# A two-layer transformer kernel: first two row tiles of the expert stage gathered without their gates, the first expert taken as fixed, and the work around the routing shared out anew

**Profile.** How to read it: one execution, slowest core, us unless ns; L and a number is a source line. 1 busy time by engine, 2 the same in 40 slices (tenths; PEclk the granted TensorE clock), 3 DMA queues, 4 the chain that set the end, 5 groups by cost and what they waited for, 6 DMA issues and landing times.

```text
span 696.1 us, 16094 instructions
## 1 busy us (share of the span) xinstructions
PE 543.5 (78%) x4919; PEld 378.0 (54%) x4919; DVE 440.4 (63%) x1605; ACT 403.7 (58%) x1051; POOL 322.9 (46%) x429
## 2 busy tenths in 40 slices
PE   5779999995128763899999998797876878759980
PEld 2224444454018752445554556586766767759980
DVE  5668989944753218578889949576644456323257
ACT  2158888862005542568998863275654466448853
POOL 3756577050015674723344074444565645564540
PEclk9999999999558995769999999899999999979995
DMA  6511440021001253373400010211111111111253
GB/s 190 157 37 43 134 117 3 2 46 21 0 7 42 41 98 122 97 206 101 131 2 1 2 47 16 47 44 42 44 49 44 49 34 43 44 42 33 96 172 101
DMA packets 54358, 44.34 MB, mean 64 GB/s; under 512 B 14867, under 2 KB 44835, under 8 KB 54150
## 3 DMA queue, kind: packets, MB, share of 16 engines
q1 hardware_dynamic: 47014, 31.71, 15.9%
q0 software_dynamic: 7264, 11.62, 6.8%
HBM read 29.86 MB, written 11.87 MB: 60 GB/s over the span
## 4 chain that ended last, share of the span: by engine, by line
PE 56%; DVE 15%; ACT 8%; issue 6%; another core or an unknown queue 6%; SPq 3%; DMA 3%; POOL 1%; ACTq 1%; DVEq 1%; POOLq 0%
PE bank L887 9%; PE bank L1298 8%; PE bank L1308 7%; PE bank L870 6%; PE bank L852 5%; PE bank L904 2%; PE bank L1254 2%; DVE passed L1907 2%; ACT queries L1621 2%; ACT prob L1435 2%; PE bank L1098 2%; DMA sum<-rt,idx_s 1%; PE bank L928 1%; DVE hit L2104 1%
## 5 line engine op out<-in xcount | busy, mean ns | idle before, releaser
L1725 DVE TENSOR_REDUCE mx<-bank 128x2 f32<-128x512 f32 x256 | 163.2, 685 | 36.6 <-PE bank L852 34.8
L1435 ACT ACTIVATE prob<-bank 128x512 f32<-128x512 f32 x256 | 142.1, 601 | 35.9 <-PE bank L870 31.2
L1621 ACT ACTIVATE queries<-bank,prob 128x128 f32<-128x128 f32 x316 | 90.7, 378 | 81.2 <-remote 40.3
L1298 PE MATMUL bank<-keys,prob 128*128 x632 | 92.5, 293 | 13.2 <-ACT keys L1604 11.8
L766 POOL DMA_INDIRECT prob<-xs,idx_g x64 | 61.8, 965 | 67.5 <-DVE idx_g L2109 25.3
L1308 PE MATMUL bank<-W,queries 128*128 x632 | 90.2, 288 | 2.7 <-DVE augs L2150 1.5
L1298 PEld LDWEIGHTS bank<-keys,prob 128*128 128x128 f32 x632 | 82.3, 203 | 18.1 <-issue 17.1
L775 POOL DMA_INDIRECT parts<-augs,idx_s x64 | 63.0, 984 | 46.9 <-DVE augs L2150 22.9
L1308 PEld LDWEIGHTS bank<-W,queries 128*128 128x128 f32 x632 | 81.0, 200 | 6.7 <-issue 4.5
L852 PE MATMUL bank<-keys,queries 32*128 32x256 f16 x512 | 78.1, 294 | 4.2 <-DVE mx L1725 2.0
L887 PE MATMUL bank<-prob,augs 128*32 128x256 f32 x1024 | 78.8, 393 | 0.0
(11 more groups left out here) (277 smaller groups left out, 1042.5 us busy)
## 6 DMA issues: line engine op xcount, KB each, us to landing
W<-in_w SPq DMA_DIRECT2D x48, 256.0 KB, 3.7
sum<-zero SPq DMA_DIRECT2D x3, 1024.0 KB, 9.4
xr<-XT SPq DMA_DIRECT2D x12, 128.0 KB, 2.1
xs<-X SPq DMA_DIRECT2D x2, 768.0 KB, 5.3
prob<-xs,idx_g POOLq DMA_INDIRECT x80
XB<-sum SPq DMA_DIRECT2D x1, 1024.0 KB, 5.1
Y<-sum SPq DMA_DIRECT2D x4, 256.0 KB
W<-sum SPq DMA_DIRECT2D x4, 256.0 KB, 5.5
```

The lines of the kernel that those rows point to most:

```text
L1298: last = nc.tensor.matmul(bank[2 + p % 2][:, P * f:P * f + P], wc[:, p % 4, P * f:P * f + P], xsT2[:, bass.ds(at, 1), :], start=True, stop ...
L1435: nc.scalar.activation(prob[:, v % 8, :, :], st_bank(b, v)[:, :], ACT.Exp, scale=SCALE).then_inc(exp_done, 1)
L1621: last = nc.scalar.activation(hid2[:, p % 4, f, :], bank[2 + p % 2][:, P * f:P * f + P], ACT.Gelu, bias=wc[:, p % 4, WB + f:WB + f + 1])
L1725: nc.vector.tensor_reduce(m_at, bank[S1B[u % 2]][:, :].rearrange("p (j k) -> p j k", j=2), AX.X, ALU.max).then_inc(s1_used, 1)
```

**Old kernel.**

| | before |
|---|---|
| median of 3 runs | 701.14 us (699.57 to 702.62) |
| profiled execution: its own time, its span | 697.85 us, 696.1 us |
| TensorE busy, share of the span | 543.5 us, 78% |
| VectorE busy | 440.4 us, 63% |
| ScalarE busy | 403.7 us, 58% |
| GpSimd busy | 322.9 us, 46% |
| mean granted TensorE clock | 0.902 |
| pair loop, first products L1298, 632 matmuls | 92.5 us |
| pair loop, second products L1308, 632 matmuls | 90.2 us |
| 64 gathers of row tiles, L766, GpSimd | 61.8 us |

**Computes.**

```python
x = L0_attn_x                                   # 8 x 256 tokens, width 128
x = _layernorm(x + _L0_attn_ref(x, ...))
x = _layernorm(x + _L0_ffn_ref(x, ...))         # 8 experts, each takes its top 256 tokens
x = _layernorm(x + _L1_attn_ref(x, ...))
x = _layernorm(x + _L1_ffn_ref(x, ...))         # 16 experts, each token takes its top 4

def _L1_ffn_ref(x, keys, w1, b1, w2, b2, rw, rb):
    E, TOP_K = (16, 4)
    diff = x[:, :, None, :] - keys
    dist2 = jnp.sum(diff * diff, axis=-1)
    logits = -dist2 + jnp.einsum('bld,ed->ble', x, rw) + rb
    topv, topi = jax.lax.top_k(logits, TOP_K)
    w = jax.nn.softmax(topv, axis=-1)
    hidden = jax.nn.gelu(jnp.einsum('bld,efd->blef', x, w1) + b1, approximate=False)
    exp_out = jnp.einsum('blef,edf->bled', hidden, w2) + b2
    sel = jnp.take_along_axis(exp_out, topi[..., None], axis=2)
    return jnp.sum(w[..., None] * sel, axis=2)
```

**Modification.**

- The normalised rows go to a second table in DRAM as well, `rows1`, without gates. Row tiles 0 and 1 are gathered from it as soon as their lists are there; their gates are gathered later from `xs1`, after row tiles 2 and 3, into two tiles of their own. So GpSimd issues 66 gathers in place of 64.
- Pair 0 is taken as row tile 0 with expert 0, without the registers.
- The sum and the reciprocal of the gates, and the gates themselves, are written around the first row list and not before the slot table.
- The inverse root of the last norm group of either layer is ScalarE's square root (with a table load before it and one after it) and VectorE's reciprocal; ScalarE, not VectorE, copies the last turned tiles. The clearing of the sums moves behind the router's exponentials.
- The choices of the first 10 tiles are written into `selz` by GpSimd, those of the last 6 by VectorE (before: 12 and 4, all by VectorE).
- Two copies into `RH` move to the start of the kernel, row indicator 3 behind the packing of the pairs, and the filler matmuls are set anew.

```diff
 # SyncE
+                if lay == 1:
+                    sp.dma_start(tiles(d["rows1"][0:P * EARLY, :]), X[:, at, :]).then_inc(rows_out, 16)
                 tail_normalised(sp, lay)
                 at = slice(EARLY, NT)
+                if lay == 1:
+                    sp.dma_start(tiles(d["rows1"][P * EARLY:TOK, :]), X[:, at, :]).then_inc(rows_out, 16)
 # GpSimd
+                if t < 2:
+                    nc.gpsimd.indirect_dma_start(xg[:, q, 0:P], None, d["rows1"],
+                                                 bass.IndirectOffsetOnAxis(idx_g[:, t:t + 1], 0)).then_inc(row_alone[t], 16)
+                    return
...
+            def gate_gather(t):
+
+                pool.sem_inc(slot_open)
+                nc.gpsimd.indirect_dma_start(xg_late[:, t, :], None, xs[1],
+                                             bass.IndirectOffsetOnAxis(idx_g[:, t:t + 1], 0)).then_inc(fetched[t], 16)
...
-                at, m = (slice(0, EARLY), slice(EARLY, NT))[n], (EARLY, NT - EARLY)[n]
-                pool.wait_ge(taken, (EARLY, NT)[n])
+                at, m = (slice(0, MARKED), slice(MARKED, NT))[n], (MARKED, NT - MARKED)[n]
+                pool.wait_ge(taken, (MARKED, NT)[n])
+                if n == 0:
+                    nc.gpsimd.tensor_scalar(selected[:, at, :], marked[:, at, 0:E1], TAKEN, None,
+                                            ALU.is_equal).then_inc(sel_ready, 1)
...
-                pool.wait_ge(xs_in[lay], 16 * 3)
...
-            for t in range(RING):
+            pool.wait_ge(rows_out, 16 * 2)
+            for t in range(2):
+                row_gather(t)
+            pool.wait_ge(xs_in[1], 16 * 3)
+            for t in range(2, 4):
+                row_gather(t)
+            for t in range(2):
+                gate_gather(t)
+            for t in range(4, RING):
                 row_gather(t)
 # TensorE
                     if t == 4:
+                        fill(8)
+                        row_turn(0)
+                        fill(3)
+                        pair_first(0, 0)
                         words = pair_tables(pe, pe_words)
-                    fill((7, 0, 4, 5, 12, 0)[t])
+                        expert = {0: pair_expert(pe, words, 0)}
+                    fill((7, 0, 2, 2, 0, 0)[t])
                     row_list_of(t)
                     if t == 1:
-                        fill(10)
+                        fill(12)
                         pair_experts()
-                fill(3)
-                for t in TURNS[-1]:
-                    row_turn(t)
-                fill(5)
-                expert = {}
                 for p in range(NPAIR + 2):
-                    if p < NPAIR:
+                    if 0 < p < NPAIR:
                         expert[p] = pair_expert(pe, words, p)
                         pair_first(expert[p], p)
-                    if p == 0:
-                        fill(5)
...
-                        fill((6, 4)[p], 7)
+                        fill(4, 7)
 # ScalarE
+                expert_copied(0, 0)
+                row_in(0)
                 words = pair_tables(act, act_words)
-                for p in range(3):
+                for p in range(1, 3):
                     expert_copied(pair_expert(act, words, p), p)
...
+            def last_norm(lay):
+
+                table_for(ACT.Sqrt, 1 + 2 * lay)
+                t0, t1 = norm_tiles(2)
+                act.wait_ge(var_ready, 7 * lay + 3)
+                nc.scalar.activation(rstd[:, t0:t1], mv[:, t0:t1, 1], ACT.Sqrt, bias=eps[:, 0:1]).then_inc(root_ready, 1)
+                table_for(ACT.Exp, 2 + 2 * lay)
+                t0, t1 = TURN[4]
+                act.wait_ge(turned, 5 * lay + 5)
+                nc.scalar.copy(XT[:, P * t0:P * t1], bank[M6][:, 0:P * (t1 - t0)]).then_inc(xt_ready, 1)
 # VectorE
                 if i == NB + 1 and u == 11:
                     tail_variance(lay, 2)
+                    if lay == 1:
+                        choice_taken(0, 3)
+                    tail_scale(lay, 2)
                     if lay == 0:
                         soft_scaled(0)
                     else:
-                        choice_taken(0, 8)
-                    tail_scale(lay, 2)
-                    if lay == 1:
-                        choice_taken(8, EARLY)
-                        choice_written(0)
-                    tail_evac(lay, 4)
+                        choice_taken(3, MARKED)
...
                 row_indicator(0)
                 row_indicator(1)
+                gates_summed()
                 row_listed(0)
+                gates_written()
...
-                for t in TURNS[-1]:
-                    row_owned(t)
...
-                    for t in TURNS[p]:
+                    for t in OWNED.get(p, []):
                         row_owned(t)
```

More of the change, by code:

```diff
@@ L46 @@
 XW = [P + E0 + 1, P + 2 * E1]
-EARLY = 12
+EARLY, MARKED = 12, 10
 TURN = [(0, 4), (4, 8), (8, 12), (12, 14), (14, 16)]
@@ L77, in list_step, with owned_step @@
     return 2 * (t - 6) // 3 if t < RING else t - 14
+def owned_step(t):
+    return max(2, turn_step(t))
+OWNED = {p: [t for t in range(NJT[1]) if owned_step(t) == p] for p in range(2, NPAIR + 4)}
 TURNS = {p: [t for t in range(NJT[1]) if turn_step(t) == p] for p in range(-1, NPAIR + 4)}
@@ L183, in program @@
         thr = sb("thr", [P, 1])
-        warm = sb("warm", [P, 1])
+        warm = sb("warm", [P, 5])
         eps = sb("eps", [P, 1])
@@ L194, in program @@
         flat = prob[:, :, :, :].rearrange("p a b c -> p (a b c)")
-        cuts = np.cumsum([0, 4 * W2AT, XRING * (P + 2 * E1)])
+        cuts = np.cumsum([0, 4 * W2AT, XRING * (P + 2 * E1), 2 * (P + 2 * E1)])
         part = [flat[:, int(a):int(b)] for a, b in zip(cuts[:-1], cuts[1:])]
@@ L198, in program @@
         xg = part[1].rearrange("p (s c) -> p s c", s=XRING)
+        xg_late = part[2].rearrange("p (s c) -> p s c", s=2)
         hid = XT[:, :].rearrange("p (s f c) -> p s f c", s=4, f=NF)
@@ L230, in program @@
         sel_at = lambda first: selz[:, first:first + E1 * NT].rearrange("p (r two) -> p r two", two=2)
+        selected = selz[:, 2:2 + E1 * NT].rearrange("p (e t) -> p t e", t=NT)
         nrow = sb("nrow", [P, 1], BF16)
@@ L329, in program @@
         w_in = sem("w_in")
+        rows_out = sem("rows_out")
         sel_ready = sem("sel_ready")
@@ L366, in program @@
         fetched = [sem(f"fetched{i}") for i in range(XRING)]
+        row_alone = [sem(f"row_alone{i}") for i in range(2)]
         sent = [sem(f"sent{i}") for i in range(4)]
@@ L441, in norm_tiles, with scaled_by_pool @@
             return ((0, EARLY), (12, 14), (14, 16))[m] if m < 3 else (4 * (m - 3), 4 * (m - 3) + 4)
+        def scaled_by_pool(n):
+            return n + 1 - (n > 2) - (n > 9)
         def join_group(n):
@@ L696, in scale @@
                 nc.gpsimd.tensor_scalar(mv[:, t0:t1, 1], mv[:, t0:t1, 1], EPS, None, ALU.add).then_inc(rstd_ready, 1)
-                pool.wait_ge(rstd_ready, n + 1)
+                pool.wait_ge(rstd_ready, scaled_by_pool(n))
                 nc.gpsimd.tensor_tensor(rstd[:, t0:t1], mv[:, t0:t1, 1], mhalf[:, t0:t1], ALU.pow).then_inc(scale_ready, 1)
@@ L706, in scale_and_shift @@
                 pool.wait_ge(neg_ready, 2 * m + 1)
-                pool.wait_ge(scale_ready, n + 1)
+                pool.wait_ge(scale_ready, scaled_by_pool(n))
                 nc.gpsimd.tensor_tensor(nmr[:, t0:t1], nmr[:, t0:t1], rstd[:, t0:t1], ALU.mult).then_inc(neg_ready, 1)
@@ L712, in tail_normalise @@
                 scale(7 * lay)
-                pool.wait_ge(scale_ready, 7 * lay + 1)
+                pool.wait_ge(scale_ready, scaled_by_pool(7 * lay))
                 for c in (1, 2):
@@ L819, in _ @@
                     tail_squares(0, 0, EARLY)
-                scale(7 * lay + 2)
                 if lay == 1:
@@ L826, in _ @@
                 pool.wait_ge(scratch_in, 16 * 3)
-                pool.wait_ge(xs_in[lay], 16 * 3)
                 if lay == 0:
+                    pool.wait_ge(xs_in[0], 16 * 3)
                     slot_steps(pool_slots)
-            for t in range(RING):
+            pool.wait_ge(rows_out, 16 * 2)
[7 more added lines that the diff above has]
+            for t in range(4, RING):
                 row_gather(t)
@@ L1283, in row_turn @@
             def row_turn(t):
-                row_fetched(pe, t)
+                if t < 2:
+                    pe.wait_ge(row_alone[t], 16)
+                else:
+                    row_fetched(pe, t)
                 if t >= 2:
@@ L1290, in pair_first @@
             def pair_first(e, p):
-                at = pair_slot(pe, e, p)
+                at = pair_slot(pe, e, p) if p > 0 else 0
                 pe.wait_ge(rows_in, min(p + 1, NJT[1]))
@@ L1631, in pair_steps @@
                     for t in COPIES[p]:
-                        row_in(t)
+                        if t > 0:
+                            row_in(t)
                     pair_hidden(p)
@@ L1635, in pair_steps, with table_for, router_exps @@
```

(43 more changed lines are left out.)

**Forecast.** A transfer between layer 1's routing and the pair loop was taken as the bound: the first gather waits for gate columns. Gains of 4.1 us there, up to 6 at pair 1, about 3.8 left: 701.1 - 3.8 = 697.3 us, range 693 to 701.

**After the run.** New time over old: 1.0047, so close to no change.

The changed kernel takes 704.20 us (median of 31 runs, 697.51 to 711.56) against 700.25 us before (31 runs, 696.54 to 704.42): a ratio of 1.0047, 95% interval 1.0030 to 1.0065, taken from the runs of either kernel that were not in the slower state. By this ratio it is slower by about 3.3 us (the medians lie 4.0 us apart), where 3.8 us were to be gained.

The account below looks back on a forecast made before the run.

Parts of the forecast that it names:

- 3 to 4 us of the gain to be left at 458.7: In the pair loop, where the old loop already waited, read as for gathers: 3 to 4 us of gain remain.
- The first gather: Row tile 0's gather, after layer 1's routing: no longer waits for the gate columns, moves forward by about 4.1 us.
- Pair 1 "up to 6 us": Second pair of the loop: gains more than pair 0, up to 6 us, as a chain wait loses most weight.
- The 4.33 us wait: In the old kernel's chain behind row tile 0: the change takes most of its weight, so pair 1 gains more.
- The way to a slower kernel: Ahead of the loop: late gates (2 us), added gathers (2.8 us) outweigh the head start; near 704 us; slower's chance 0.07.
- Table loads: In both layers' last norm: two loads take back part of the list's gain; in layer 0 they about cancel the root.
- The strongest rival, the clock: Experiments' theory, 440 to 452 us: TensorE, short of filler, at half clock (0.50), lost the early start; no chance given.

Follow-up runs that it names:

- paced gathers: The changed kernel with gathers 4 to 7 each waiting until the row tile four places before has been turned; 703.11 us, ratio 1.0028 to the kernel before.

**Why the prediction was wrong.**

**Outright: the kernel lost time because VectorE now reads the gates of row tiles 0, 1 and 2 only at step 2 of the pair loop.** Gathered tiles land in a ring of 8 places, and GpSimd may issue gather 8 only when VectorE has read the gates of row tile 0. So gather 8 went out 37.2 us after the last attention copy and not 30.8, behind a GpSimd idle of 7.4 us. TensorE turns row tile 8 just ahead of pair 2's second product (at 461.4 us, 3.8 us after the gather's start), so the sums from pair 2 on wait for it, and pair 3's came 4.7 us later. Done alone, on a kernel with only the routing part of the change (the new root, the moved copies and markings), the late reading moved the ratio to before from 0.9978 to 1.0029: 3.6 us, with an interval of 0.9 to 6.2 us. Undone alone in the changed kernel, it moved it from 1.0047 to 1.0018 (2.0 us), and undone in the changed kernel with more filler from 1.0041 to 1.0005 (2.5 us). Each of these two is within its noise; together they give 0.0032, with an interval of 0.0005 to 0.0058.

The traces agree without exception. In all five kernels with the late reading (the changed one, with more filler, with lists 4 and 5 first, with paced gathers, and the routing part with the late reading alone) gather 8 started 1.02 to 1.03 us after the reading began, and pair 3's sum came 43.7 to 47.5 us after the last attention copy. In the five with an early reading it came at 41.4 to 43.4 us.

**In the changed kernel this wait protects nothing for gathers 8 and 9.** The gates of row tiles 0 and 1 no longer land in the ring but in two tiles of their own, so their places are free once TensorE has turned them (at 439.35 and 442.48 us); yet the code still waits for the reading. Taking that wait off these two gathers was not tried.

**"3 to 4 us of the gain to be left at 458.7": the step that cost the forecast.** The prediction counted each added gather at 1.42 us, let row tiles 4 and 5 come later, and gave no reason why 3 to 4 us should be left behind them. What it left out was the wait inside the gather for the ring's place, and that the change moves the event which frees it: a line in VectorE's order, 5 readings at once at 456.55 us, where the kernel before read row tile 0 at 447.04 us. At the place where a gain was to be left, the loss was 4.7 us in this trace. The sizes ahead of it were off as well, mostly to the change's favour: an added gather cost 1.25 us, and gathers 2 and 3, forecast 1 us sooner at most, started 0.9 us sooner in the changed kernel's trace and 2.0 to 2.4 us sooner in the five traces of its variants.

**The first gather: right, slightly over-sized.** The forecast was 4.1 us for taking the wait for the gate columns off the first gather. From the last attention copy it was 3.3 us (17.72 to 14.46): the list came 1.24 us sooner (0.6 forecast), but GpSimd starts the gather 2.0 us behind the list, since it still has the places of the choices to finish. Pair 0's first product gained 2.6 us.

**Pair 1 "up to 6 us": the first step in time that failed.** It gained 0.3 us in the changed kernel's trace and 1.2 to 1.5 us in four of its variants. The 4.33 us wait in the chain of the kernel before was taken for the landing of row tile 1. But TensorE now waits 3.07 us for VectorE's row indicators before lists 6 and 7 and only then comes to pair 1; VectorE writes those behind lists 4 and 5, which TensorE makes behind pair 0's first product, and behind the loading of its registers. And the unnamed wait did not go away: in the changed kernel's chain it ends with the copy of row tile 2 and is 6.52 us long. With lists 4 and 5 moved ahead, pair 1 did start 3.3 us sooner, and the kernel took 705.11 us (ratio 1.0072): there an early pair 1 was worth nothing, since pairs 2 and 3 did not follow.

**The way to a slower kernel was near, in part by luck.** "Late gates and two added gathers", some 3 us for row tiles 4 to 10, "near 704 us" comes to the measured 704.20 us. Its mechanism holds only in part: the gate columns did go out 1.6 us later, but row tile 6 was gathered no later (27.88 us after the attention copy before, 27.62 after), no table load shows as a loss, and the delay begins at row tile 8, at the ring.

**Table loads: no loss seen.** In layer 0 the new root and its table loads were said to cancel; from the last attention copy to the copy ahead of the first search step it gained 0.6 us (7.94 to 7.37). The routing part alone measured 0.9978 (0.9954 to 1.0002).

**The strongest rival, the clock, fell as the main cause.** TensorE was at 1.2 GHz for 12 us in the changed kernel's trace. With 53 more filler matmuls it had the full clock there, and the kernel still took 1.0041 of before; cutting the filler in the kernel before to that of the change cost nothing (0.9999). With the changed kernel's own filler the clock from 440 to 460 us was 0.61 in its trace and 0.77 to 0.83 in three variants that kept that filler, so the low clock is not even a fixed trait of it.

**What stays open.** Forecast and measurement lie 7 us apart, and the late reading accounts for 2.0 to 3.6 us of that. With the gates read early the changed kernel is still at 1.0018 and, with filler as well, at 1.0005, while the routing part alone has 0.9978. These 2 to 3 us, within the intervals, lie in the early gathers, the two added ones, the fixed pair 0 or the order of lists 4 and 5; they were not split. The trace with early gates was ahead of before until pair 9 (58.0 against 59.9 us after the attention copy), and the medians do not show it.

**What to carry to other kernels.**

Before work is moved to an earlier or a later place in an engine's order, list which semaphore waits of other engines hang on it: here a reading moved behind "because its data comes later" was also the event that freed a ring's place, and it cost 2 to 3.6 us, about what the head start gave. An early start of a pipeline's first item is worth what its third and fourth items gain; follow one item past the depth of the ring before counting it. And when two traces of a noisy kernel are compared, measure from a common event just ahead of the change: here the same place of the program lay between 420.4 and 425.6 us in the ten traces of this study, the earliest and the latest both in kernels with the change. One trace is not enough for the rest either: the wait for the gate columns ended 1.2 to 1.5 us later in one of six traces of nearly the same code.

**What the runs showed of the hardware.**

- TensorE can stand still with no wait that the profile names. In the run with lists 4 and 5 first, its last matmuls are shown as done by 446.9 us, none with a wait of its own, and ScalarE and VectorE got the results only at 451.24 and 451.27 us. The same is seen in the kernel before (both engines released at 448.97 and 449.01) and after (451.30 and 451.34). In these three it ended 1.1 to 1.7 us after the last of a run of back-to-back gathers by GpSimd (447.84, 450.21, 449.54 us). It is also in the traces of before with less filler, of the routing part alone and of the routing part with the late reading, so in six of the ten; with the routing part alone it ended at 451.18 us, 3.4 us after such a run (447.76) and in the middle of a later gather. In the other four traces the turned tile reached ScalarE within 0.5 us. Matmul ends are modelled in the profile, and no run here shows the cause.
- The mean granted clock says little about this kernel's time, and it changes from run to run of one kernel: from 0.871 to 0.904 in 33 runs of the kernel before, where the ten at 0.898 or more took 700.6 us in the mean and the others 700.1 us, and from 0.864 to 0.900 in 29 runs of the changed kernel, with 703.4 us for the eight above 0.885 and 703.2 us for the others. Only with more filler were the four runs at 0.885 or more faster (700.9 us against 704.0 us for eight), too few to tell.
- In a run of gathers each costs GpSimd 1.25 us (starts at 439.94, 441.19, 442.44 us in the kernel after), less than the 1.42 us that the first two showed. Leaving the 32 gate numbers out of the 160 of a row makes the second gather no shorter: 0.95 us busy (at 436.27), 0.96 before.
